# Second attention of a 16-row audio tower: 64-row keys and queries by selection products, one product a score, and four result tiles in the expert stage

## The edit

Keys and queries of a group come from one projection into 128 rows (key rows, then query rows). Their high part is rounded to a narrower format; a product with minus the identity takes it off in PSUM, and what is left is the low part. Products with selection matrices spread both parts into 64 rows for each head, so that one product gives a score with the parts, and the maximum stands in spare rows of the same 64. Heads are handled two at a time: a unit is one token tile of two heads. The maxima of the next group are made beside the scores of this one, unit by unit; they are turned at the end of the group and added to the queries by one VectorE instruction. Everything that follows a row's attention is put in the loop of the row after it. The probabilities have one tile instead of four by head. The expert stage has four result tiles instead of two.

The diff, cut to its core:

```diff
+YB = 4
 ...
+        def loop_units(values):
+            units = [(kind, i) for i in range(8) for kind in ("max", "score")]
+            units.insert(12, ("q", 0))
+            if values:
+                units.insert(6, ("v", 0))
+            return units + [("k", 0), ("turn", 0)]
+        UNITS = [(g, *u) for g in range(G2) for u in loop_units(g == 0)]
+        assert len(UNITS) % 3 == 0
+        def place2(g, kind, i=0):
+            return UNITS.index((g, kind, i))
+        def bank2(g, kind, i=0):
+            return pair[place2(g, kind, i) % 3]
 ...
+        def taken(b, g, kind, i):
+            m = b * G2 + g
+            if kind == "max":
+                return max2_done, 8 * (m + 1) + i + 1
+            if kind == "score":
+                return exp2_done, 8 * m + i + 1
+            if kind == "v":
+                return v2_kept, b + 1
+            if kind == "turn":
+                return qf_done, m + 2
+            return (q2_done if kind == "q" else k2_done), m + 3
+        def pair_free(pe, b, g, kind, i=0):
+            at = place2(g, kind, i) - 3
+            while True:
+                row = b
+                if at < 0:
+                    row, at = b - 1, at + len(UNITS)
+                if isinstance(row, int) and row < -1:
+                    return
+                if not skipped(row, *UNITS[at][0:2]):
+                    pe.wait_ge(*taken(row, *UNITS[at]))
+                    return
+                b, at = row, at - 3
+        def unit(i):
+            return i // 2, i % 2
 ...
+            def project2(m, g, b):
+                pe.wait_ge(z2_split, b + 1)
+                w = slice(P_WKQ + 128 * g, P_WKQ + 128 * (g + 1))
+                split_product(pm[:, 0:S], v_hi[:, w], v_lo[:, w], zc_hi[:, :], zc_lo[:, :]).then_inc(p2_made, 1)
+            def take_high(m):
+                pe.wait_ge(xh_done, m + 1)
+                pe.matmul(pm[:, 0:S], minus[:, :], x_hi2[:, :], start=False, stop=True, skip_group_check=True).then_inc(p2_less, 1)
+            def spread(b, g, kind, m, at, made):
+                pe.wait_ge(xl_done, m + 1)
+                pair_free(pe, b, g, kind)
+                for i in range(2):
+                    dst = bank2(g, kind)[:, i, 0:S]
+                    pe.matmul(dst, sel[:, at + 2 * i, :], x_hi2[:, :], start=True, stop=False)
+                    mm = pe.matmul(dst, sel[:, at + 2 * i + 1, :], x_lo2[:, :], start=False, stop=True)
+                mm.then_inc(made, 1)
+            def max_unit(b, g, i):
+                m, (t, n) = b * G2 + g + 1, unit(i)
+                if i == 0:
+                    pe.wait_ge(q2_done, m + 1)
+                    pe.wait_ge(k2_done, m + 1)
+                pair_free(pe, b, g, "max", i)
+                for a in range(2):
+                    mm = pe.matmul(bank2(g, "max", i)[0:R, a, 0:S], q2[1 - g][:, n, t * R:(t + 1) * R], k2[1 - g][a][:, n, :],
+                                   start=True, stop=True)
+                mm.then_inc(s2_made, 1)
+            def turn_max2(b, g):
+                m = b * G2 + g + 1
+                pe.wait_ge(max2_done, 8 * m + 8)
+                pair_free(pe, b, g, "turn")
+                for n in range(2):
+                    for t in range(NT):
+                        mm = pe.transpose(bank2(g, "turn")[:, n, t * R:(t + 1) * R], mx2[1 - g][:, t, n, :], ident[0:R, 0:R])
+                mm.then_inc(max2_turned, 1)
+            def score_unit(b, g, i):
+                m, (t, n) = b * G2 + g, unit(i)
+                if i == 0:
+                    pe.wait_ge(qf_done, m + 1)
+                pair_free(pe, b, g, "score", i)
+                for a in range(2):
+                    mm = pe.matmul(bank2(g, "score", i)[0:R, a, 0:S], k2[g][a][:, n, t * R:(t + 1) * R], q2f[g][:, n, :],
+                                   start=True, stop=True)
+                mm.then_inc(st2_made, 1)
 ...
-            def maxima2(n, g, j, use, first=False):
-                pe.wait_ge(qa_done, 1 + n + 1)
-                for half in range(2):
-                    if not first:
-                        pair_free(pe, n, use + half)
-                    for t in range(2):
-                        tok = slice((2 * half + t) * R, (2 * half + t + 1) * R)
-                        mm = pe.matmul(pair[PAIR[use + half]][0:R, t, 0:S], qa[j][:, tok], ka[g][:, :], start=True, stop=True)
-                    mm.then_inc(s2_made, 1)
-            def turn_max2(n, j):
-                pe.wait_ge(max2_done, 2 * n + 2)
-                pe.matmul(pm[32 * j:32 * j + NT, 0:R], mx[:, :], ident[0:R, 0:R], start=True, stop=True,
-                          tile_position=(0, 32 * j)).then_inc(max2_turned, 1)
-            def scores2(n, g, j, use):
-                pe.wait_ge(max2_kept, n + 1)
-                for half in range(2):
-                    pair_free(pe, n, use + half)
-                    for t in range(2):
-                        tok = slice((2 * half + t) * R, (2 * half + t + 1) * R)
-                        dst = pair[PAIR[use + half]][0:R, t, 0:S]
-                        pe.matmul(dst, kb[g][:, tok], qb[j][:, :], start=True, stop=False)
-                        mm = pe.matmul(dst, ka[g][:, tok], qa[j][:, :], start=False, stop=True)
-                    mm.then_inc(st2_made, 1)
-            def mix2(m, g):
-                if isinstance(m, int) and m == 0:
-                    pe.matmul(pv[:, 0:S], cst[:, C_ONES:C_ONES + 128], cst[:, C_BLK:C_BLK + S], start=True,
-                              stop=True).then_inc(o4_made, 1)
-                    return
-                pe.wait_ge(exp2_done, 2 + m * 8)
-                pe.wait_ge(v2_kept, 1 + m)
+            def mix2(b, g, post):
+                m = b * G2 + g
+                pe.wait_ge(exp2_done, 8 * m + 8)
+                pe.wait_ge(v2_kept, b + 1)
+                if post:
+                    pe.wait_ge(t_kept if g else of_kept, b)
+                elif g:
+                    pe.wait_ge(o_tok_done, m)
                 for t in range(NT):
                     for j in range(4):
-                        mm = pe.matmul(pv[32 * j:32 * j + 32, 0:S], val2[:, t, 4 * g + j, :], prob2[j][:, t, :],
+                        mm = pe.matmul(pv[32 * j:32 * j + 32, 0:S], val2[:, t, 4 * g + j, :], prob2[:, j, t, :],
                                        start=t == 0, stop=t == NT - 1, tile_position=(0, 32 * j))
                 mm.then_inc(o4_made, 1)
 
 ...
-            def row2(b, routes):
+            pe.wait_ge(k2_zero, 1)
+            project2(0, 0, 0)
+            take_high(0)
+            spread(-1, 0, "q", 0, 0, xq_made)
+            spread(-1, 0, "k", 0, 4, xk_made)
+            project2(1, 1, 0)
+            for i in range(6):
+                max_unit(-1, 1, i)
+            take_high(1)
+            spread(-1, 1, "q", 1, 0, xq_made)
+            for i in range(6, 8):
+                max_unit(-1, 1, i)
+            spread(-1, 1, "k", 1, 4, xk_made)
+            turn_max2(-1, 1)
+            def row2(b, post, routes, last=False):
                 for g in range(G2):
 ...
-                        turn_max2(n, j)
-                        maxima2(n + 1, g if j < 3 else other, (j + 1) % 4, use)
-                        if j == 0:
-                            if g == 0:
-                                pe.wait_ge(lg_done, 1 + b)
-                            else:
-                                pe.wait_ge(u_done, b + 1)
-                            mix2(m, other)
 ...
-                        scores2(n, g, j, use + 2)
-                        if j == 0 and g == 0 and routes:
-                            rank(b)
-                        if j == 0:
-                            turn_o4(m)
 ...
+                    m = b * G2 + g
+                    more = not (last and g)
+                    for i in range(8):
+                        if more:
+                            max_unit(b, g, i)
+                        score_unit(b, g, i)
+                        if i == 0 and (g or post):
+                            turn_o4(m - 1)
+                        if g == 0:
+                            if i == 1 and routes:
+                                rank(b - 2)
+                            if i == 2:
+                                values2(b)
+                            if i == 3 and post:
+                                turn_o(b - 1)
+                            if i == 7 and post:
+                                out_product(b - 1)
+                        elif post:
+                            if i == 4:
+                                turn_t(b - 1)
+                            if i == 6:
+                                logits(b - 1)
+                        if not last:
+                            if i == 2:
+                                if g:
+                                    if post:
+                                        pe.wait_ge(u_done, b)
+                                elif routes:
+                                    pe.wait_ge(rank_kept, b - 1)
```

(206 more changed lines are left out.)

390 lines of the change are left out of this document (102 added, 288 removed).

## The computation

```python
q = (x @ Wq + bq).reshape(b, s, H, HD)        # H = 8 heads, HD = 16
k = (x @ Wk + bk).reshape(b, s, H, HD)
v = (x @ Wv + bv).reshape(b, s, H, HD)
scores = jnp.einsum('bqhd,bkhd->bhqk', q, k) / jnp.sqrt(jnp.float32(HD))
attn = jax.nn.softmax(scores, axis=-1)
o = jnp.einsum('bhqk,bkhd->bqhd', attn, v).reshape(b, s, d) @ Wo + bo
h = _layernorm(x + o, ln1_g, ln1_b)
t = h.reshape(b * s, d)
probs = jax.nn.softmax(t @ gate_W + gate_b, axis=-1)
idx = jnp.argmax(probs, axis=-1)              # one of 8 experts a token
gw = jnp.max(probs, axis=-1)
hid = jax.nn.gelu(jnp.einsum('nd,edf->enf', t, W1) + b1[:, None, :])
out_all = jnp.einsum('enf,efd->end', hid, W2) + b2[:, None, :]
out = jnp.einsum('ne,end->nd', jax.nn.one_hot(idx, E, dtype=t.dtype), out_all) * gw[:, None]
```

## Baseline

| | |
|---|---|
| time, median of 3 runs | 2408.48 us (2408.36 to 2409.71) |
| the profiled execution's own time | 2408.66 us |
| its span | 2406.8 us |
| TensorE (PE) busy | 2234.9 us (93%) |
| VectorE (DVE) busy | 1605.6 us (67%) |
| ScalarE (ACT) busy | 1200.4 us (50%) |
| GpSimd (POOL) busy | 402.3 us (17%) |
| largest shares of the chain that ended last | PE 67%, DVE 17%, issue 6%, DMA 4% |

### One profiled run, no edit

How to read it: one execution, slowest core, us unless ns; L and a number is a source line. 1 busy time by engine, 2 the same in 40 slices (tenths; PEclk the granted TensorE clock), 3 DMA queues, 4 the chain that set the end, 5 groups by cost and what they waited for, 6 DMA issues and landing times.

```text
span 2406.8 us, 42756 instructions
## 1 busy us (share of the span) xinstructions
PE 2234.9 (93%) x13937; PEld 1782.4 (74%) x13937; DVE 1605.6 (67%) x3849; ACT 1200.4 (50%) x1751; POOL 402.3 (17%) x602
## 2 busy tenths in 40 slices
PE   8689999999999999999999979999999999994897
PEld 3368988898888888898889856666656565652786
DVE  1466766777666766676677758777877787783333
ACT  2454544445444545454444536655666565652442
POOL 1000000000000000000000011323323332333344
PEclk9679999999999999999999989999999999996998
DMA  4000000000000000000000000000000000001774
GB/s 116 0 1 1 1 0 0 0 0 0 0 0 0 0 0 0 0 0 0 0 0 0 0 0 1 10 9 17 9 9 13 13 9 9 15 11 52 257 249 119
DMA packets 25718, 55.32 MB, mean 23 GB/s; under 512 B 10198, under 2 KB 10204, under 8 KB 25552
## 3 DMA queue, kind: packets, MB, share of 16 engines
q1 hardware_dynamic: 13392, 41.42, 5.6%
q0 software_dynamic: 11712, 12.37, 2.0%
q10 hardware_dynamic: 576, 1.06, 0.1%
HBM read 40.10 MB, written 15.68 MB: 23 GB/s over the span
## 4 chain that ended last, share of the span: by engine, by line
PE 67%; DVE 17%; issue 6%; DMA 4%; POOL 3%; ACT 1%; DVEq 1%; POOLq 0%; SPq 0%; ACTq 0%
PE ps L508 22%; DVE mx L1216 6%; PE ps L481 5%; PE ps L519 5%; PE ps L495 4%; PE ps L496 4%; PE ps L454 3%; PE ps L456 3%; PE ps L455 3%; PE ps L416 3%; DMA out<-y,xr 2%; PE ps L636 2%; PE ps L620 2%; PE ps L621 2%; PE ps L488 1%
## 5 line engine op out<-in xcount | busy, mean ns | idle before, releaser
L508 PE MATMUL ps<-val,prob 124*128 124x129 f32 x4864 | 606.0, 275 | 0.2 <-ACT prob L862 0.2
L508 PEld LDWEIGHTS ps<-val,prob 124*128 124x128 f32 x4864 | 591.9, 192 | 18.5 <-ACT prob L862 0.4
L862 ACT ACTIVATE prob<-ps 124x992 f32<-124x992 f32 x256 | 243.5, 998 | 250.5 <-PE ps L496 250.5
L1148 DVE TENSOR_REDUCE mx<-ps 124x2 f32<-124x992 f32 x256 | 292.8, 1186 | 99.4 <-PE ps L481 99.3
L1216 DVE TENSOR_REDUCE mx<-ps 124x2 f32<-124x992 f32 x258 | 294.1, 1180 | 3.7 <-PE ps L605 1.7
L1423 POOL MEMSET prob<- 124x64 f32 (+6 forms) x224 | 70.0, 313 | 1305.1 <-PE ps L488 1288.6
L921 ACT ACTIVATE prob<-ps 124x992 f32<-124x992 f32 x256 | 246.6, 993 | 77.8 <-PE ps L621 75.9
L620 PE MATMUL ps<-qb,kb 128*124 128x496 f32 x512 | 212.2, 414 | 25.2 <-DVE mx L1216 15.7
L1123 DVE TENSOR_SCALAR mixed<-ps,rden 128x16 f32<-128x16 f32 (+7 forms) x944 | 209.3, 331 | 6.6
L495 PE MATMUL ps<-xb,yb 68*124 68x496 f32 x512 | 209.7, 410 | 0.8 <-DVE xb L1129 0.8
L496 PE MATMUL ps<-xa,ya 128*124 128x496 f32 x512 | 199.2, 389 | 0.0
(11 more groups left out here) (184 smaller groups left out, 3617.3 us busy)
## 6 DMA issues: line engine op xcount, KB each, us to landing
we<-in_moe_w SPq DMA_DIRECT2D x39, 578.0 KB, 4.8
xr<-routed SPq DMA_DIRECT2D x39, 258.0 KB, 4.0
toks<-in_xt SPq DMA_DIRECT2D x4, 750.0 KB, 9.7
routed<-pad SPq DMA_DIRECT2D x5, 258.0 KB, 4.2
out<-y,xr POOLq DMA_INDIRECT x78, 3.7
routed<-pad ACTq DMA_DIRECT2D x4, 258.0 KB, 4.3
mixed<-in_att_w SPq DMA_DIRECT2D x1, 1024.0 KB, 19.7
routed<-pay,place_i POOLq DMA_INDIRECT x64, 4.2
```

What stands on the lines that cost most here:

```text
L508: mm = pe.matmul(bank[:, at:at + D + 1], prob[h % 2][:, t, col:col + 128], val[:, t, h, :], start=opens and t == 0, stop=closes and t == N ...
L862: act.activation(prob[h % 2][:, 2 * half:2 * half + 2, offset(h):offset(h) + S], sc[0:R, 2 * half:2 * half + 2, 0:S], ACT.Exp, scale=1.0 / ...
L1148: dve.tensor_reduce(mx1[:, 64 + 2 * half:66 + 2 * half], sc[0:R, 2 * half:2 * half + 2, 0:S], AX.X, ALU.max).then_inc(max_done, 1)
```

## A guess before measuring

Rows of the second attention were taken as bound by handovers between TensorE, VectorE and ScalarE. Rows 48, start -12, first and last rows 4, experts 8 sum to 48 us less, so 2360 us, range 2318 to 2404 us.

## On the chip

Change in run time: -1.5%.

The changed kernel takes 2371.73 us in the median of 4 runs (2370.31 to 2372.88) against 2408.42 us (2407.81 to 2409.71) for the kernel before: a ratio of 0.9847, 95% interval 0.983 to 0.9864, or 36.7 us less. The profiled spans are 2368.0 and 2406.8 us, so 38.8 us lie between the two traces.

| stage | before, us | after, us | difference |
|---|---|---|---|
| up to the end of the first attention | 1410.8 | 1408.7 | -2.1 |
| from there to the start of row 0's loop | 16.4 | 29.7 | +13.3 |
| the sixteen rows, up to the start of the last value product | 751.2 | 712.6 | -38.6 |
| last value product to the first tile | 54.0 | 55.4 | +1.4 |
| 39 tiles of the experts | 162.0 | 149.1 | -12.8 |

A forecast was written before the change was run, and what follows sets the result against it.

The forecast's parts named there:

- What bounds the old rows: Second attention, row of 47.0 us: no engine fills it; handovers between TensorE, VectorE and ScalarE through three bank pairs bind it.
- The new row: Second attention after the change: a row comes to about 44 us from 47.0 us; 16 rows give 48 us.
- VectorE's load: Second attention, one row: VectorE's busy time falls from 35.7 us to about 29 us.
- the place of the wait for an exponential and a copy: Second attention, each group: the first turn of outputs waits for an exponential and a copy; no separate size given.
- TensorE's load: Second attention, one row: 7 us of score products removed, about 6 us of selection products and 16 transposes added.
- The start: Ahead of the second attention's rows: grows by some 12 us, a whole group's maxima being made with nothing beside them.
- First and last rows: Second attention's ends: the last row and the lighter first give back 4 us.
- Experts: Expert stage: TensorE idles 9.6 us behind VectorE, which waits for stores; four result tiles should give about 8 us.
- The additions of maxima: Second attention, VectorE: two additions a row over 992 columns, estimated at 1.3 us from the 496-column copy.
- Cause and rival: Second attention rows: TensorE's string of work sets them, or else VectorE and the handovers at each head; no chance given.

## Review

### Why the prediction was right in its outcome and wrong in a term

The prediction was 2360 us, in 2318 to 2404 us; 2371.73 us were measured. Its sum was a gain of 48 us; the change gave 36.7 us. That the two lie so close is in part luck. The fourteen rows between the first and the last fell by 22.8 us, where the forecast's 3 us a row make 42 us, while the experts gave 5 us and the start with the first and last rows 4.5 us more than their terms.

**The main cause.** The change is faster because a score is one product instead of two: with the second product put back alone the changed kernel took 2429.98 us, 58.3 us more, and was slower than the kernel before (2408.06 us beside it). Two smaller gains stand beside it. Eight products on VectorE of the size of the removed copies, put back alone, cost 30.4 us; four result tiles put into the kernel before alone gave 12.4 us. Together these would be 101 us, if such gains add up, which no run shows, and 36.7 us were measured: the new order and its selection products would then take back some 64 us, net of the lighter first and last rows. Of that, 35.2 us is one place in the order, shown by moving the turn of the outputs, with VectorE's division behind it, one unit later (2336.55 us); 10 to 13 us is the longer start, read from the traces. The remaining 16 to 19 us (selection products, transposes, the other waits) were not separated.

**What bounds the old rows: right in part.** The prediction held that no engine fills the row of 47 us, naming VectorE and ScalarE, and that handovers between TensorE, VectorE and ScalarE bound it. It left out TensorE, which its own window shows busy for 43.5 us of a row (44.5 us in a row read by itself) and which waited only 2.3 us. Yet TensorE's work alone did not set the row either: one pass a score in the kernel before, alone, gave 10.4 us of 115 us of products; copies of maxima cut to 16 columns, alone, gave 28.5 us of 64 us.

**The new row: this step failed, in size.** It was put at 44 us, to give 48 us over 16 rows; it takes 45.58 us, 1.4 us less than before and not 3. VectorE's load was foreseen well (29 us, measured 30.1), ScalarE's nearly (hardly less; 28.2 to 26.1 us), and so was the place of the wait for an exponential and a copy ahead of the turn of outputs. TensorE's load was not: half of the score products taken off (7 us) and selection products and transposes added (about 6 us) leave it about 1 us lighter, and it became 6.4 us lighter, in part because one projection for keys and queries also halves the projection products, from 12 to 6 a row. The sum of the waits was not foreseen either: TensorE's waits grew from 2.3 to 7.4 us a row, 3.1 us of them for that copy of the outputs, and ate some 5 us of the 6.4 us of busy time that left it. With that turn one unit later the row is 43.4 us, below the forecast.

**The start: right. First and last rows: too small.** The start was to cost 12 us and cost 13.3 us, or 9.7 us when both kernels are cut at the first scores. It has little beside it: four fills of 0.92 us on GpSimd come ahead of the first projection, and eight maxima of 1.1 to 1.2 us stand in line. The first and last rows were to give back 4 us beside 3 us each like any row, 10 us in all. They gave 15.8 us (12.2 us by the other cut), as row 0 takes 38.3 and row 15 37.0 us: a deeper pipeline moves work from these rows to the start.

The granted clock is no reason for the longer start. It is low there in both kernels, 0.50 in 16.4 us before and 0.76 in 29.7 us after (length, then busy us and count of PE, PEld, DVE, ACT, POOL, then clock and DMA):

```profile
1410.80:1427.20 16.40, 7.44 (x21) 4.62 (x21) 4.32 (x6) 5.25 (x8) 4.18 (x6) 0.50 0.00 0
1408.68:1438.39 29.71, 15.66 (x50) 9.47 (x50) 10.21 (x10) 9.00 (x10) 7.92 (x9) 0.76 0.00 1
```

In the changed kernel TensorE stood 7.5 us without a product ahead of the first projection. From there to 1422.5 us a product of 496 columns takes 0.41 us, the lower of two levels (1.2 GHz), and from 1422.8 us on 0.22 us, the higher (2.4 GHz). The Trainium skill says of this ("TensorE: Matmul & The Clock Gate", section "What's actually happening") that "the default state is throttled, and activity releases the throttle"; the trace agrees with it here, with 0.41 us at first and 0.22 us later.

**Experts: too small.** 8 us were forecast from TensorE's 9.6 us of idle time; the stage fell by 12.8 us in the traces and the kernel by 12.4 us with the tiles alone. TensorE now goes from tile to tile in 3.73 us, and VectorE, which waited 61.6 us for stores, does so no more.

**The additions of maxima: right.** They were estimated at 1.3 us each and took 1.19 us. The Trainium skill ("VectorE: DVE Perf Modes", section on the TRN2 errata) gives (N + 151) / 0.96 ns for such an addition of N columns in 32 bits. By that rule 992 columns take an estimated 1.19 us, 496 columns 0.67 us and 16 columns 0.17 us; the trace agrees for the additions, with 1.19 us. The copies of maxima, which multiply by a mask, took as much as the rule gives for an addition, 0.67 and 0.17 us; the eight products put back, which read SBUF alone, took 0.71 us.

**Cause and rival.** That less VectorE work and fewer handovers alone made the gain is refuted by the two passes put back (+58.3 us); that TensorE's products alone made it is refuted by the eight VectorE products put back (+30.4 us). Two things stay open. What the fewer handovers are worth by themselves was not measured. And whether the single pass needs the new order, or only a lighter VectorE beside it, is not shown: no run had the single pass and the short copies together in the old order.

### What to carry to other kernels

When two engines both hold up a loop, relieving one may give little, and the same relief can be worth several times as much after the other has been relieved and the work put in another order: one pass a score was worth 10.4 us in the kernel before and 58.3 us in the changed one. After such a change, read first which waits of the busiest engine are new and move what comes behind them: here a turn of outputs that stood one unit too early cost 35.2 us of a change that brought 36.7 us. Add the waits to the forecast of a row as well as the work, and when an in-order engine needs another's result, put one unit of its own work between.

### What was not expected of the hardware

With one of the two products a score left out of the kernel before, TensorE's granted clock fell to 0.50, which is 1.2 GHz, in several rows, though TensorE's longest stretch without a product ahead of the fall shown here was 1.3 us. Five neighbouring windows of that kernel (length, then busy us and count of PE, PEld, DVE, ACT, POOL, then clock and DMA):

```profile
1682.00:1686.00 4.00, 2.68 (x18) 1.80 (x16) 4.00 (x8) 3.25 (x4) 0.00 (x0) 1.00 0.00 0
1686.00:1690.00 4.00, 3.72 (x16) 2.19 (x15) 3.68 (x6) 1.76 (x3) 3.04 (x3) 1.00 0.00 0
1690.00:1694.00 4.00, 2.42 (x8) 1.13 (x8) 3.36 (x4) 3.15 (x5) 1.92 (x4) 0.90 0.00 0
1694.00:1698.00 4.00, 3.98 (x15) 3.15 (x15) 1.12 (x7) 2.83 (x4) 0.60 (x1) 0.50 0.00 0
1698.00:1702.00 4.00, 4.00 (x28) 1.28 (x30) 3.15 (x6) 0.60 (x1) 0.00 (x0) 0.75 0.00 0
```

Ahead of the fall TensorE was busy 2.4 to 3.7 us in each 4 us, while VectorE made the norm and maxima. The clock was back at full in the window after these. In the thirteen rows from 1510 to 2126 us the seven with a mean granted clock of 0.91 to 0.93 took 47.9 to 50.1 us, and the six with 0.97 to 0.99 took 45.6 to 46.6 us. So taking work off TensorE alone can cost it clock as well as gain it idle time: the rows with a fall kept nothing of what the single pass gave the others. What decides on a fall is not shown. The same work at 1540 to 1556 us of this kernel, with TensorE busy 3.1, 2.6, 3.0 and 2.8 us in four such windows, kept the full clock. In the changed kernel the granted clock is 1.00 over its sixteen rows, 0.94 in the last.
